# Reordering side work in the prologue of a four-layer graph network, and one gather maximum in its loop

### Which function is being tuned?

```python
# A = adj != 0, 1024x1024 per graph; x is (8, 1024, 128)
h = jnp.maximum(_layernorm(x, axis=-1), 0.0)
# L0: the first S = 25 neighbours of each node, elementwise maximum of their rows
vals, idx = jax.lax.top_k(jnp.where(A, pri, neg_inf), 25)
agg = feats.max(axis=2)                 # feats = h[idx], invalid ones -inf
x = x + relu(concatenate([h, agg]) @ W0 + b0)
# L1 and L3, one head each; L2 with four heads of 32 features
h = jnp.maximum(_layernorm(x, axis=-1), 0.0)
wh = h @ W
e = leaky_relu((wh @ a1)[:, None] + (wh @ a2)[None, :], 0.2)
x = x + act(softmax(where(A, e, -9e15)) @ wh)   # act: elu in L1, none in L2 and L3
```

### Which lines change?

On DVE, ACT, PE and in the DMA queue of SyncE, the prologue's pieces are put in another order. The tables of graphs 1 to 7 are built and stored earlier. Several lists of sets and maxima come later; the maximum of tile 6 and the second list of graph 1 now follow the join of the first half. In the loop, the maximum of tile 1 of the next graph moves from (2, 0), the first step of layer 2, to (1, 7), the last step of layer 1. No instruction is added or removed.

```diff
--- before.py
+++ after.py
@@ -103,7 +103,7 @@
     NEAR = {(1, 4): (4, 5), (2, 9): (6, 7), (3, 5): (8, 9)}
     CODES = {(1, 5): 4, (2, 10): 6, (3, 6): 8}
     LISTS = {(1, 0): 3, (1, 6): 4, (2, -1): 5, (2, 11): 6, (3, -1): 7, (3, 6): 8}
-    MAXIMA = {(1, 2): 0, (2, 0): 1, (2, 3): 2, (2, 7): 3, (2, 14): 4, (3, 1): 5, (3, 7): 6}
+    MAXIMA = {(1, 2): 0, (1, 7): 1, (2, 3): 2, (2, 7): 3, (2, 14): 4, (3, 1): 5, (3, 7): 6}
     ONE_HOTS = {(1, 5): 0, (2, -1): 1, (2, 10): 2, (2, 12): 3}
     UNIT_MAXIMA = {(2, -1): 0, (3, 0): 3}
     HALF_NORMS = ((1, 6), (2, 13))
@@ -431,12 +431,13 @@
             load_adj(0, 7)
             load_x(0)
             load_adj(1, 0)
+            for b in (1, 2):
+                store_table(b)
             load_adj(1, 1)
-            for b in (1, 2, 3, 4):
+            for b in (3, 4, 5):
                 store_table(b)
             load_adj(1, 2)
-            for b in (5, 6):
-                store_table(b)
+            store_table(6)
             load_adj(1, 3)
             store_table(7)
             load_adj(1, 4)
@@ -983,51 +984,51 @@
             take_maximum(0, 0)
             list_sets(0, 4)
             fold_pick(3)
-            list_sets(0, 5)
+            stats_of(5, 6)
             fold_pick(4)
-            take_maximum(0, 1)
-            stats_of(5, 6)
-            fold_pick(5)
             stats_of(7)
             invert(meanvar_all[:, 1:B], rstd_all[:, 1:B], shift_all[:, 1:B])
-            take_maximum(0, 2)
+            fold_pick(5)
+            take_maximum(0, 1)
+            list_sets(0, 5)
             near_tiles(0, 6, 7)
             fold_pick(6)
+            build_sets(1)
+            fold_pick(7)
+            build_sets(2)
+            fold_pick(8)
+            take_maximum(0, 2)
             list_sets(0, 6)
-            fold_pick(7)
+            fold_pick(9)
+            build_sets(3)
+            for pair in (0, 1):
+                bring_forward(0, pair)
+            fold_pick(10)
+            take_maximum(0, 3)
             list_sets(0, 7)
-            fold_pick(8)
-            take_maximum(0, 3)
-            build_sets(1)
-            fold_pick(9)
-            bring_forward(0, 0)
-            build_sets(2)
-            fold_pick(10)
-            build_sets(3)
             fold_pick(11)
-            take_maximum(0, 4)
             build_sets(4)
             fold_pick(12)
-            bring_forward(0, 1)
             build_sets(5)
+            fold_pick(13)
+            take_maximum(0, 4)
+            fold_pick(14)
+            build_sets(6)
+            fold_pick(15)
+            next_rows()
             near_tiles(1, 0, 1)
-            fold_pick(13)
-            next_rows()
             list_sets(1, 0)
-            fold_pick(14)
+            fold_pick(16)
             take_maximum(0, 5)
-            fold_pick(15)
-            build_sets(6)
-            fold_pick(16)
+            fold_pick(17)
             build_sets(7)
-            fold_pick(17)
-            take_maximum(0, 6)
-            list_sets(1, 1)
             for u in range(18, NU_0):
                 fold_pick(u)
             for pair in (2, 3):
                 bring_forward(0, pair)
             join(0, 0)
+            take_maximum(0, 6)
+            list_sets(1, 1)
             for b in (B - 2, B - 1):
                 dve.wait_ge(table_stored[b], STORES[b] * 16)
             step.restart()
@@ -1235,23 +1236,23 @@
                 keep_mask(0, t)
                 cast_mask(0, t + 1)
             keep_ranks(0, 4)
+            norm_sets(1)
             for t in (6, 7):
                 keep_mask(0, t)
                 cast_mask((t + 1) // T, (t + 1) % T)
+            norm_sets(2)
             keep_ranks(0, 6)
-            norm_sets(1)
-            norm_sets(2)
+            norm_sets(3)
+            norm_sets(4)
             for half in range(2):
                 keep_turned(0, 0, half, hT)
-            norm_sets(3)
-            norm_sets(4)
+            norm_sets(5)
             keep_mask(1, 0)
             cast_mask(1, 1)
-            norm_sets(5)
+            norm_sets(6)
             keep_mask(1, 1)
+            cast_mask(1, 2)
             keep_ranks(1, 0)
-            cast_mask(1, 2)
-            norm_sets(6)
             norm_sets(7)
             keep_mask(1, 2)
             cast_mask(1, 3)
@@ -1580,29 +1581,27 @@
             turn_mask(0, 7)
             units_0(5)
             rank_pair(0, 6, ps_s)
-            units_0(6)
             make_codes(0, 6)
-            units_0(7)
+            units_0(6, 7, 8)
+            units_0(9)
             make_codes(0, 7)
-            units_0(8, 9)
+            units_0(10, 11)
             turn_early(0, 0)
             turn_early(0, 1)
-            units_0(10)
+            units_0(12)
             turn_agg(0, 0)
-            units_0(11)
             turn_mask(1, 0)
-            units_0(12)
+            units_0(13)
             turn_mask(1, 1)
             rank_pair(1, 0, ps_s)
-            units_0(13)
+            units_0(14, 15)
             make_codes(1, 0)
-            units_0(14, 15, 16)
-            make_codes(1, 1)
-            units_0(*range(17, NU_0))
+            units_0(*range(16, NU_0))
             turn_mask(1, 2)
             pe.wait_ge(rank_kept, 2 * T + 4)
             sage_bias()
             sage_h(0)
+            make_codes(1, 1)
             with pe.Fori(0, B - 2) as b:
                 turn(b, True, True)
             turn(B - 2, True, False)
```

### What did one profiled run look like?

How to read it: one execution, slowest core, us unless ns; L and a number is a source line. 1 busy time by engine, 2 the same in 40 slices (tenths; PEclk the granted TensorE clock), 3 DMA queues, 4 the chain that set the end, 5 groups by cost and what they waited for, 6 DMA issues and landing times.

```text
span 2240.0 us, 51681 instructions
## 1 busy us (share of the span) xinstructions
PE 1569.0 (70%) x20011; PEld 1224.1 (55%) x20053; DVE 1610.1 (72%) x4038; ACT 1055.3 (47%) x2129; POOL 1528.7 (68%) x1422
## 2 busy tenths in 40 slices
PE   3978568756687577766688576875877766773676
PEld 2435447645466356555476364663565664662575
DVE  4887787657877777757876678767778578765564
ACT  3232555434744456425555347434465356533453
POOL 4787777777677777777677776777777777771000
PEclk7989789867888698787898678985988778985787
DMA  6355421343233322334213431233323432220000
GB/s 208 102 198 179 95 67 42 79 90 86 50 59 88 87 70 52 74 77 94 62 45 80 90 85 48 58 88 88 69 50 77 91 77 48 49 60 17 1 3 11
DMA packets 95008, 167.62 MB, mean 75 GB/s; under 512 B 26514, under 2 KB 59924, under 8 KB 92692
## 3 DMA queue, kind: packets, MB, share of 16 engines
q0 software_dynamic: 45056, 92.36, 20.9%
q1 hardware_dynamic: 49684, 71.65, 9.6%
HBM read 142.94 MB, written 20.97 MB: 73 GB/s over the span
## 4 chain that ended last, share of the span: by engine, by line
PE 38%; DVE 29%; issue 13%; ACT 12%; POOL 4%; DMA 2%; SPq 1%; DVEq 0%; ACTq 0%; POOLq 0%
PE ps_acc L1486 10%; ACT edges L1106 6%; POOL gathered L475 4%; PE ps_s L1284 4%; DVE edges L706 4%; PE ps_acc L1432 3%; PE ps_acc L1311 3%; PE ps_acc L1494 3%; PE ps_x L1396 3%; DVE part L782 3%; DVE edges L718 2%; PE ps_s L1311 2%; ACT cols L1168 2%; PE ps_acc L1499 2%; PE ps_acc L1284 2%
## 5 line engine op out<-in xcount | busy, mean ns | idle before, releaser
L475 POOL DMA_INDIRECT gathered<-h_table,index x1408 | 1526.2, 1084 | 497.0 <-issue 450.6
L1486 PE MATMUL ps_acc<-part,edges 128*128 128x129 bf16 x6144 | 447.5, 237 | 188.8 <-DVE edges L709 188.8
L1486 PEld LDWEIGHTS ps_acc<-part,edges 128*128 128x128 bf16 x6144 | 406.5, 106 | 222.5 <-DVE edges L709 179.6
L1494 PE MATMUL ps_acc<-part,edges 128*128 128x66 bf16 x6144 | 311.0, 198 | 123.3 <-DVE edges L718 114.9
L1168 ACT ACTIVATE cols<-ps_acc,t_neg 128x33 f32<-128x33 f32 (+1 forms) x384 | 126.9, 336 | 558.8 <-PE ps_acc L1486 377.7
L1494 PEld LDWEIGHTS ps_acc<-part,edges 128*128 128x128 bf16 x6144 | 273.4, 101 | 142.8 <-DVE edges L718 85.0
L1499 PE MATMUL ps_acc<-npart,mask 128*128 128x66 bf16 x3072 | 273.5, 200 | 0.0
L1106 ACT ACTIVATE edges<-ps_x,s_steep 128x1024 bf16<-128x1024 f32 x224 | 235.8, 1118 | 57.1 <-PE ps_x L1396 45.0
L1045 ACT ACTIVATE h<-xc,shift,rstd 128x128 f32<-128x128 f32 x192 | 79.0, 483 | 219.1 <-DVE shift L518 217.1
L1499 PEld LDWEIGHTS ps_acc<-npart,mask 128*128 128x128 bf16 x3072 | 170.5, 101 | 0.0
L595 DVE TENSOR_TENSOR gathered<-gathered 128x768 f32<-128x768 f32 (+3 forms) x128 | 159.1, 1243 | 13.2 <-DMA gathered<-h_table,index 11.0
(11 more groups left out here) (163 smaller groups left out, 2713.9 us busy)
## 6 DMA issues: line engine op xcount, KB each, us to landing
adj_in<-in_adj_dram SPq DMA_DIRECT2D x64, 512.0 KB
gathered<-h_table,index POOLq DMA_INDIRECT x1408
h_table<-edges SPq DMA_DIRECT2D x16, 1024.0 KB, 6.4
edges<-in_x_dram SPq DMA_DIRECT2D x8, 512.0 KB, 5.0
x_next<-h_table SPq DMA_DIRECT2D x32, 128.0 KB
h<-h_table SPq DMA_DIRECT2D x32, 128.0 KB
x_next<-in_x_dram SPq DMA_DIRECT2D x8, 512.0 KB
out_dram<-xc SPq DMA_DIRECT2D x16, 256.0 KB
```

The lines of the kernel that those rows point to most:

```text
L475: nc.gpsimd.indirect_dma_start(out=gathered[:, t % SLOTS, k * C:(k + 1) * C], out_offset=None, in_=rows, in_offset=bass.IndirectOffsetOnAx ...
L1486: ins = nc.tensor.matmul(acc[:, side * D1:(side + 1) * D1], edges[:, 2 * side, j, t * P:(t + 1) * P], part[:, k, at:at + D1], start=(j == ...
L1494: nc.tensor.matmul(acc[:, g * 2 * D1:(g + 1) * 2 * D1], edges[:, g0 + g, j, t * P:(t + 1) * P], part[:, k, at:at + 2 * D1], start=(j == g ...
```

### How long did it take before?

| quantity | value |
|---|---|
| median of 3 runs | 2242.03 us (2241.72 to 2247.99) |
| the profiled execution | 2241.72 us, span 2240.0 us |
| PE busy | 1569.0 us (70%) |
| DVE busy | 1610.1 us (72%) |
| ACT busy | 1055.3 us (47%) |
| POOL busy | 1528.7 us (68%) |
| indirect gathers (L475, POOL) | 1408, 1084 ns each, 1526.2 us busy, 497.0 us idle before them, of which 450.6 us issue |

### Did it help?

Slower: a run takes 2.8% more time than it did.

The changed kernel takes 2306.11 us (median; 2303.77 to 2308.47) against 2241.88 us before (four runs of each). The ratio is 1.0283, 95% interval 1.0259 to 1.0306: slower by 64 us, where 11 us were forecast. The profiled execution took 2302.73 us, span 2301.0 us.

The account below looks back on a forecast made before the run. The attention chain over PE, DVE and ACT was taken to pace most turns, with GpSimd having slack. Sum: 2242.0 + 28.7 (maximum) - 11.0 (gathers) - 4 (prologue) - 3 (contention) = about 2253 us, range 2228 to 2264 us.

Parts of the forecast that it names:

- What sets the pace: Most turns: the attention chain over PE, DVE and ACT sets the pace; GpSimd, waiting 45.2 us for slots, has slack.
- The maximum in the loop: End of layer 1: the maximum of tile 1 ahead of DVE's last pair passes on 4.1 us, 7 turns, +28.7 us.
- The rival that the prediction named: Later in each turn, slack in layers 2 and 3 absorbs the shift: about 2227 us; chance of faster 0.26.
- Given back by the gathers: GpSimd's slot wait goes, shortening the end only where DVE waited for gathers: at most 11.0 us gained.
- The further 3 us from less contention: After layer 2 starts, less contention may return another 3 us.
- The prologue: PE's mask waits of 5.87 and 3.51 us should go; about 4 of those 9.4 us kept as gain.
- The direction: Whole kernel: slower by over 0.3%, chance 0.60, at 2253 us against 2242.0 us before.

### Why the prediction had the direction right and the size wrong

The forecast was slower, 2253 us within 2228 to 2264 us. It took 2306 us. Two terms of the sum failed: the prologue, forecast as a gain of 4 us, was a loss of some 30 us, and the maximum in the loop cost 41 us where 28.7 us were booked.

**What sets the pace.** The prediction said that the attention chain over PE, DVE and ACT paces most turns, and that GpSimd's gathers have slack. Right. In the changed kernel GpSimd waits 123.4 us for freed slots, 45.2 us before, and DVE no longer waits for any gathered row.

**The maximum in the loop: right mechanism, mis-sized term.** The prediction said that the maximum of gathered tile 1, moved ahead of DVE's last pair of layer 1, passes its own 4.1 us on in each of 7 turns, 28.7 us. With this move alone in the old kernel the seven turns grew by 41.2 us, 5.9 us each, and the time from 2243.0 to 2273.1 us. What was missing lies behind PE's wait. The maximum delays the last pair of layer 1 (43.8 to 47.8 us for that stage), so the normalised rows come late and PE waits 3.2 us for them where it had waited for nothing. Behind the wait, the 10 us from the transposes ran at a granted clock of 0.66 (0.83 in two of the seven turns) instead of 1.00, that is with much of it at the lower level (1.2 GHz) instead of all at 2.4 GHz. Four transposes took 1.63 instead of 0.87 us, and from the last pair to the first pair of layer 2 a turn lost 2.2 us more (45.7 to 47.9 us). The Trainium skill, page "TensorE: Matmul & The Clock Gate", section "Part 1: The HAM clock gate", says that the throttled clock is the default state and that activity releases it; the trace agrees: PE was busy 9.87 us of those 10 us at 0.66, and the next 10 us ran at 1.00. With the same maximum placed behind the norm instead of ahead of the pair, PE did not wait for the rows, the clock stayed 1.00, and the kernel took 2250.0 us: 23 us less for the same work. That run does not hold the clock alone, since the pair is earlier too. Nor is its clock higher as a whole: ahead of the transposes it is the lower one (0.66 against 0.80), over the seven turns both runs have 0.81, and PE is busy only 6.4 us less (1300.5 against 1306.9 us). What differs is where the slow stretch lies: from the transposes to the end of the sixteen matmuls behind them PE needs 4.2 instead of 6.3 us. How the 23 us divide between this and a better overlap stays open. The rival that the prediction named, that slack later in the turn takes the shift up, did not hold: all stages outside the ones named gave back 0.2 us a turn, and even behind the norm the maximum cost 2.5 us a turn.

**Given back by the gathers: right in the number, not in what was said of GpSimd.** The prediction had GpSimd's waits for freed slots vanish and the end of the kernel gain at most the 11.0 us that DVE waited for gathers. The slot waits did not vanish: they grew, to 123.4 us, and to 84.7 us with the moved maximum alone. But the stretch from the last turn's start to the end fell from 224.5 to 213.9 us, 10.6 us, as DVE's wait of 9.7 us for the last gather went.

**The further 3 us from less contention: did not come.** The prediction expected this once layer 2 had started. With the maximum moved ahead of the pair, layer 2 from first to last pair took 51.7 us, as before, and the stage ahead of its first pair 33.8 us, 33.0 us before.

**The prologue: the step that failed.** The prediction looked at PE's two waits for late masks late in the prologue (5.87 and 3.51 us), took them as gone, and booked a gain of 4 us. It was a loss of 30.7 us at the start of the first turn (209.7 to 240.4 us). Of the two waits one went, and the other grew to 6.50 us with another of 3.36 us behind it. What it left out is what the work moved forward in ACT's queue would itself wait for. The normalisation of graph 1's sets moved ahead of masks 6 and 7; it needs the norm of graphs 1 to 7, which DVE ended at 113.3 us before and 103.6 us after. ACT stood 27.97 us on it, with copies and casts of 1 us each behind, then PE stood 12.55 us and DVE 13.19 us. Later the sets of graph 6 (5.97 us for a stored table) and a cast (4.04 us for a load) came ahead of the ranks, and DVE stood 17.43 us. The first stop could be read before: the diff shows `norm_sets(1)` ahead of `keep_mask(0, 6)`, and the timeline before shows those masks copied at 89.95 and 97.26 us, well ahead of 113.3 us.

**The direction.** It came out right through the loop alone. There the prediction's terms give 28.7 - 11.0 - 3 = 14.7 us of loss, and 30.0 us were measured; for the prologue its sign was wrong, 4 us of gain against 29.3 us of loss with the prologue's new order alone.

**The main cause of the outcome.** About half is ACT's order in the prologue, where short work that PE needs stands behind normalisations that wait. With the first two graphs' sets put back behind masks 6 and 7 and their ranks, the changed kernel took 2284.8 us instead of 2306.1; with the sets of graph 6 and one cast put back behind the ranks of graph 1 as well, 2271.5 us. The other half is the maximum ahead of layer 1's last pair: alone in the old kernel it took the time from 2243.0 to 2273.1 us. With all three put back, and every other reordering kept, the kernel took 2246.4 us, against 2242.7 us of the kernel before in the same comparison.

### What carries over to other kernels?

An instruction moved forward in an engine's queue brings its own wait with it, and everything behind pays for it. For each moved piece, look up when its input is produced in the old timeline, and which short pieces now stand behind it that feed another engine; ACT was the least busy of the four engines (46%) and still cost 35 us. Where a delay reaches PE as a new wait, count the slower matmuls behind it too, not only the wait. And a wait for free slots on an engine that the others hardly wait for says little of the time: here such waits went from 45.2 to 123.4 us, and only the 11.0 us that DVE had waited for gathers could be gained.

### What did the runs show of the hardware?

A delay that reached PE as a short wait cost more than the wait. With 3.26 us of wait ahead of the transposes the granted clock was 0.66 over the next 10 us, the transposes took 1.63 us, and sixteen 128x140 f32 matmuls took 4.84 us; with the same maximum behind the norm, and so without the wait, the clock there was 1.00, the transposes took 0.84 us and the matmuls 3.5 us (0.74 and 2.51 us with a wait of 0.27 us between). The mean clock of the seven turns was 0.81 in both kernels, and in the 10 us ahead of the transposes the one without the wait had the lower clock (0.66 against 0.80): what differs is which work met the lower clock. Over the whole changed kernel the 384 matmuls of that line grew from 100.0 to 112.6 us.
